# Second layer of a two-layer graph kernel: row maxima as a broadcast row, shift pairs on partition halves, last steps by row tiles

### What does this kernel compute?

```python
def _L1_gnn_ref(x, W, a, adj):
    h = jnp.einsum('bnf,fo->bno', x, W)
    s1 = jnp.einsum('bno,o->bn', h, a[:256, 0])
    s2 = jnp.einsum('bno,o->bn', h, a[256:, 0])
    e = jax.nn.leaky_relu(s1[:, :, None] + s2[:, None, :], negative_slope=0.2)
    e = e + (1.0 - adj.astype(h.dtype)[None]) * -1000000000.0
    attention = jax.nn.softmax(e, axis=-1)
    return jnp.einsum('bnm,bmo->bno', attention, h)
...
x = _layernorm(x + _L1_gnn_ref(x, L1_gnn_W, L1_gnn_a, adj), axis=-1)
```

### What was edited?

The four diagonal tiles per block (`mdiag`) become one row of 512 shifts, the same on every partition (`shift_row`). `row_max` leaves its result in `top`; TensorE spreads it with four matmuls against the identity (`spread_tops`), and ScalarE applies the leaky function while copying it (`make_shift_row`). The two shifts of a step read 64 partitions each, the first half and the second half, and are issued together. `RUNS` deals the running maxima out anew over the steps, and `row_max` and `run_transpose` move. The last two steps of the last block are summed row tile by row tile (`gat_last`); the end of the normalisation goes by the groups `LAST`, with three stores for the last block in place of two.

```diff
-            def make_mdiag(n):
-                act.wait_ge(neg_max_made, n + 1)
...
-                for t in range(NT):
-                    last = act.activation(mdiag[:, n % 2, t, :], ident[:, :], ACT.Copy, scale=neg_max[:, t:t + 1])
-                last.then_inc(mdiag_made, 1)
+            def make_shift_row(n):
+                act.wait_ge(tops_spread, n + 1)
...
+                act.activation(shift_row[:, n % 2, :], D, ACT.Prelu, alpha=SLOPE).then_inc(shift_row_made, 1)
...
-        RUNS = ((2, 3, 3, 3, 3, 2, 1, 3), (2, 2, 1, 2, 3, 2, 1, 3), (2, 2, 1, 2, 3, 2, 0, 0), (0,) * CH)
+        RUNS = ((2, 3, 3, 3, 3, 2, 0, 2), (3, 2, 2, 2, 3, 2, 0, 2), (3, 2, 2, 2, 3, 2, 0, 0), (0,) * CH)
...
-        def shifts_due(v):
-            return min(UNITS, v + 6 + min(v // 8, 2))
+        def shifts_due(k):
+            return min(NB * CH, k + 3 + min(k // CH, 1))
...
             def row_max(n):
+                G = D[:, 0:NT]
                 dve.wait_ge(run_T, n + 1 + AHEAD)
                 dve.tensor_reduce(G, D.rearrange("p (t c) -> p t c", t=NT), AX.X, ALU.max).then_inc(max_step, 1)
-                dve.scalar_tensor_tensor(neg, G, -1.0, s1, ALU.mult, ALU.subtract).then_inc(max_step, 1)
...
-                dve.scalar_tensor_tensor(neg_max[:, :], neg, SLOPE, neg, ALU.mult, ALU.min).then_inc(neg_max_made, 1)
+                dve.wait_ge(max_step, 2 * n + 1)
+                dve.tensor_tensor(top[:, :], G, s12[:, bass.ts(n, NT), 0], ALU.add).then_inc(max_step, 1)
...
-            def shift(u):
-                n, j = divmod(u // KT, CH)
...
-                pe.wait_ge(g_leaky, max(u + 1, LOGITS))
-                pe.matmul(logit(u), lhsT=onesb, rhs=mdiag[:, n % 2, :, :].rearrange("p t c -> p (t c)"),
-                          start=False, stop=True, skip_group_check=True).then_inc(g_shift, 1)
+            def spread_tops(n):
+                pe.wait_ge(max_step, 2 * n + 2)
+                for t in range(NT):
+                    last = pe.matmul(D[:, t * P:(t + 1) * P], lhsT=top[:, t:t + 1].to_broadcast([P, P]), rhs=identb[:, :],
+                                     start=True, stop=True)
+                last.then_inc(tops_spread, 1)
+
+            def shift(k):
+                n, j = divmod(k, CH)
...
+                pe.wait_ge(g_leaky, max(KT * (k + 1), LOGITS))
+                for i in range(KT):
+                    part = slice(i * DH, (i + 1) * DH)
+                    pe.matmul(logit(KT * k + i), lhsT=minus_part[part, :], rhs=shift_row[part, n % 2, :],
+                              start=False, stop=True, skip_group_check=True).then_inc(g_shift, 1)
...
+            def gat_last():
+                for q in range(NT):
+                    for k in (NB * CH - 2, NB * CH - 1):
+                        pe.wait_ge(g_rest_pool, k + 1)
+                        last = gat_part(k, q)
+                    last.then_inc(acc_done, 1)
...
+        LAST = (slice(0, 2), slice(2, 3), slice(3, 4))
...
-                sp.dma_start(out_v[NB - 1, :, half(1)], x1t[:, half(1), :]).then_inc(stored, 16)
+                    sp.dma_start(out_v[NB - 1, :, t], x1t[:, t, :]).then_inc(stored, 16)
...
             def finish_last():
...
+                    g = t - 1
+                    dve.wait_ge(last_stats, t + 1)
+                    for i in range(NT)[LAST[g]]:
+                        last = dve.bn_aggr(mv[:, i, :], st[:, i, :])
+                    last.then_inc(last_mean, 1)
...
+                for t, done in zip((2, 3), last_two):
+                    dve.wait_ge(last_rstd, t)
+                    dve.tensor_scalar(x1t[:, t, :], r1[:, t, :], mv[:, t, 0:1], rs[:, 1, t:t + 1],
+                                      ALU.subtract, ALU.mult).then_inc(done, 1)
```

More of the change, by code:

```diff
@@ L65, in adj_resnorm_kernel @@
     GLAG = 2
-    G_DVE_REST = ()
     G_LIFT = 10.0 * float(np.log(2.0))
@@ L116, in adj_resnorm_kernel @@
         shared = sb("shared", [P, NT, P], F32)
-        mdiag = sb("mdiag", [P, 2, NT, P], BF16)
+        shift_row = sb("shift_row", [P, 2, BLK], BF16)
         bo_hi, bo_lo = (shared[:, 2 * i:2 * i + 2, :].rearrange("p t c -> p (t c)").bitcast(F16)[:, 0:F] for i in range(2))
@@ L125, in adj_resnorm_kernel @@
         bo_rows = rows[:, 0, 0:F // 2].bitcast(F16)
-        ones16 = mdiag[:, 1, 0, :].bitcast(F16)
+        ones16 = shift_row[:, 1, 0:P].bitcast(F16)
         s12 = sb("s12", [P, MT, 2], F32)
@@ L134, in adj_resnorm_kernel @@
         g_lift = sb("g_lift", [P, 1], F32)
-        msm = sb("msm", [P, 2, NT], F32)
-        neg_max = sb("neg_max", [P, NT], F32)
+        top = sb("top", [P, NT], BF16)
         nmr = sb("nmr", [P, NT], F32)
@@ L154, in adj_resnorm_kernel @@
         run = kf[:, 6 * BLK:7 * BLK]
-        onesb = kf[:, 7 * BLK:7 * BLK + P // 2].bitcast(BF16)
+        minus_part = kf[:, 7 * BLK:7 * BLK + P // 2].bitcast(BF16)
         pbf = probs[:, :, :, :].rearrange("p s i c -> p (s i c)").bitcast(BF16).rearrange(
@@ L223, in adj_resnorm_kernel @@
         run_step, run_T, max_step = sem("run_step"), sem("run_T"), sem("max_step")
-        neg_max_made, mdiag_made = sem("neg_max_made"), sem("mdiag_made")
+        tops_spread, shift_row_made = sem("tops_spread"), sem("shift_row_made")
         s1_psum, s1row_made = sem("s1_psum"), sem("s1row_made")
@@ L227, in adj_resnorm_kernel @@
         g_leaky, g_shift, g_added, g_exped = sem("g_leaky"), sem("g_shift"), sem("g_added"), sem("g_exped")
-        g_rest_dve, g_rest_pool = sem("g_rest_dve"), sem("g_rest_pool")
+        g_rest_pool = sem("g_rest_pool")
         g_used, acc_done, lrz_made, acc_read = sem("g_used"), sem("acc_done"), sem("lrz_made"), sem("acc_read")
         stored, last_two = sem("stored"), [sem(f"last_tile{t}") for t in (2, 3)]
+        last_stats, last_mean, last_eps, last_rstd = sem("last_stats"), sem("last_mean"), sem("last_eps"), sem("last_rstd")
+        last_shift, last_pair = sem("last_shift"), sem("last_pair")
         AHEAD = 1
@@ L236, in adj_resnorm_kernel @@
         block = ctx.enter_context(nc.Block())
-        MAXSTEPS = 2
         MAX_AT = 6
@@ L442, in batch @@
                     store(n)
-                sp.wait_ge(ln_done[2], 1)
+                sp.wait_ge(last_pair, 1)
                 sp.dma_start(out_v[NB - 1, :, half(0)], x1t[:, half(0), :]).then_inc(stored, 16)
-                for done in last_two:
+                for t, done in zip((2, 3), last_two):
                     sp.wait_ge(done, 1)
-                sp.dma_start(out_v[NB - 1, :, half(1)], x1t[:, half(1), :]).then_inc(stored, 16)
+                    sp.dma_start(out_v[NB - 1, :, t], x1t[:, t, :]).then_inc(stored, 16)
             batch()
-            sp.wait_ge(stored, (NB + 1) * 16 + AHEAD)
+            sp.wait_ge(stored, (NB + 2) * 16 + AHEAD)
         @block.gpsimd
@@ L455, in _ @@
                 pool.sem_inc(s, AHEAD)
-            pool.memset(mdiag[:, 0, :, :], 0.0).then_inc(zeros_made, 1)
+            pool.memset(shift_row[:, 0, :], 0.0).then_inc(zeros_made, 1)
             pool.memset(ident[:, :], 0.0).then_inc(const_made, 1)
@@ L638, in _ @@
             pool.memset(Vg[:, :, 0, 0:1], 1.0).then_inc(h_ones, 1)
-            pool.memset(onesb, 1.0).then_inc(h_ones, 1)
+            pool.memset(minus_part, -1.0 / DH).then_inc(h_ones, 1)
             for h in range(2):
@@ L654, in _ @@
                 n, j = divmod(k, CH)
-                if j not in G_DVE_REST:
-                    g_rest(pool, k, g_rest_pool)
+                g_rest(pool, k, g_rest_pool)
                 if n == NB - 1 and j in LATE_RSTD:
@@ L660, in _ @@
                     normalise_late(g, t)
-            for h in range(2):
-                rstd_half(2, 0, h)
+            for g, tiles in enumerate(LAST):
+                pool.wait_ge(last_mean, g + 1)
+                pool.tensor_scalar(rs[:, 0, tiles], mv[:, tiles, 1], EPS, None, ALU.add).then_inc(last_eps, 1)
+                pool.wait_ge(last_eps, g + 1)
+                pool.tensor_tensor(rs[:, 1, tiles], rs[:, 0, tiles], mhalf[:, tiles], ALU.pow).then_inc(last_rstd, 1)
         @block.scalar
@@ L817, in gat @@
                         leaky(2 * k + 3)
-                    if not last and j == MAX_AT:
-                        make_mdiag(n + 1)
+                    if not last and j == MAX_AT + 1:
+                        make_shift_row(n + 1)
                     act.wait_ge(g_added, 2 * k + 2)
@@ L874, in _ @@
                 leaky(u)
+            make_shift_row(0)
             for n in range(1, NB):
@@ L878, in _ @@
                 gat(n)
-            normalise(2, 0, 0, x1t)
-            act.wait_ge(ln_shift[2], 2)
-            act.activation(x1t[:, 2, :], r1[:, 2, :], ACT.Identity, scale=rs[:, 1, 2:3], bias=nmr[:, 2:3]).then_inc(last_two[0], 1)
+            act.wait_ge(last_shift, 1)
+            for t in range(2):
+                last = act.activation(x1t[:, t, :], r1[:, t, :], ACT.Identity, scale=rs[:, 1, t:t + 1], bias=nmr[:, t:t + 1])
+            last.then_inc(last_pair, 1)
         @block.vector
@@ L1133, in run_max @@
```

(102 more changed lines are left out.)

### What did one profiled run look like?

The page is one execution under the profiler, slowest core; times in us unless marked ns, Lnnn a source line. Parts: engine busy times, 40 slices in busy tenths (PEclk is TensorE's granted clock), DMA queues, the critical chain, the costliest instruction groups (busy, mean ns, idle before and its releaser), DMA issues.

```text
span 474.2 us, 12537 instructions; the slowest of 8 cores (472.0 to 474.2 us)
## 1 busy us (share of the span) xinstructions
PE 436.3 (92%) x5323; PEld 321.6 (68%) x5339; DVE 400.1 (84%) x692; ACT 314.8 (66%) x391; POOL 348.4 (73%) x291
## 2 busy tenths in 40 slices
PE   6998999999999989999988999988977989999994
PEld 3564767777776766786766776757843877787883
DVE  2455889999998989899999899999988899998734
ACT  2336768886755958766949655655677687868671
POOL 1333778899798799889899788987764565656791
PEclk9899999999999999999999999999998999999999
DMA  7898500743001020401310101001010000000022
GB/s 159 182 148 141 84 2 1 118 63 47 1 3 46 1 46 3 100 14 46 46 26 1 46 3 46 1 1 47 1 46 2 1 0 1 2 1 0 1 87 92
DMA packets 17255, 19.67 MB, mean 41 GB/s; under 512 B 1328, under 2 KB 15664, under 8 KB 17200
## 3 DMA queue, kind: packets, MB, share of 16 engines
q0 software_dynamic: 7488, 8.39, 12.4%
q1 hardware_dynamic: 9168, 9.97, 7.3%
q10 hardware_dynamic: 544, 0.52, 0.4%
HBM read 23.07 MB, written 2.10 MB: 53 GB/s over the span
## 4 chain that ended last, share of the span: by engine, by line
PE 56%; DVE 22%; POOL 8%; ACT 7%; issue 5%; POOLq 0%; DVEq 0%; ACTq 0%
PE R L1451 9%; PE S L1420 9%; DVE probs L951 9%; PE S L1372 5%; POOL prest L538 5%; PE S L1577 5%; PE S L1578 5%; PE S L1579 5%; PE R L1372 5%; PE R L1447 3%; ACT probs L704 3%; PE R L1448 2%; PE R L1449 2%; PE R L1556 2%; DVE st L990 2%
## 5 line engine op out<-in xcount | busy, mean ns | idle before, releaser
L538 POOL TENSOR_TENSOR prest<-probs 128x1024 f16<-128x1024 f32 x96 | 182.8, 1918 | 40.2 <-ACT probs L704 39.9
L704 ACT ACTIVATE probs<-probs,lift 128x1024 f32<-128x1024 f32 x128 | 145.5, 1148 | 80.1 <-DVE probs L951 79.7
L951 DVE SCALAR_TENSOR_TENSOR probs<-S,limit 128x1024 f32<-128x1024 f32 x128 | 151.3, 1215 | 2.1 <-PE S L1420 1.8
L1420 PE MATMUL S<-Q,K 64*128 64x512 f16 x768 | 96.3, 378 | 10.1 <-DVE probs L951 8.8
L1447 PE MATMUL R<-V,probs 128*128 128x65 f16 x768 | 100.7, 194 | 3.7 <-DVE osb L978 1.6
L1447 PEld LDWEIGHTS R<-V,probs 128*128 128x128 bf16 x768 | 83.6, 113 | 29.6 <-issue 18.5
L1448 PE MATMUL R<-V,probs 128*128 128x64 f16 x768 | 100.6, 194 | 0.0
L1449 PE MATMUL R<-V,prest 128*128 128x65 f16 x768 | 99.4, 192 | 0.0
L1451 PE MATMUL R<-V,probs 128*128 128x65 f32 x512 | 89.7, 288 | 0.0
L1451 PEld LDWEIGHTS R<-V,probs 128*128 128x128 f32 x512 | 76.7, 190 | 0.0
L1449 PEld LDWEIGHTS R<-V,prest 128*128 128x128 f16 x768 | 72.4, 99 | 0.0
(11 more groups left out here) (202 smaller groups left out, 798.0 us busy)
## 6 DMA issues: line engine op xcount, KB each, us to landing
limit<-adj POOLq DMA_DIRECT2D x12, 512.0 KB, 11.1
xin<-x SPq DMA_DIRECT2D x4, 512.0 KB, 4.0
Q<-x1t SPq DMA_DIRECT2D x4, 512.0 KB, 2.9
probs<-x SPq DMA_DIRECT2D x2, 512.0 KB, 11.0
Q<-adj POOLq DMA_DIRECT2D x4, 256.0 KB, 4.6
out<-xTh SPq DMA_DIRECT2D x2, 512.0 KB, 3.1
xin<-x SPq DMA_DIRECT2D x2, 256.0 KB, 4.5
x1t<-x SPq DMA_DIRECT2D x1, 512.0 KB, 9.8
```

Of the source, the lines that this page charges most:

```text
L538: pool.tensor_tensor(prest[:, t % SLOTS, :, :], probs[:, t % SLOTS, :, :], pbf[:, t % SLOTS, :, :], ALU.subtract).then_inc(pool_rest_made, 1)
L704: act.activation(probs[:, t % SLOTS, :, :], probs[:, t % SLOTS, :, :], ACT.Exp, scale=1.0 / SC, bias=lift[:, 0:1]).then_inc(exped, 1)
L951: dve.scalar_tensor_tensor(probs[:, t % SLOTS, :, :], S[:, t % 2, :, :], -CLIP, limit[:, tile(t), blk(n)].unsqueeze(1).to_broadcast([P, 2, ...
L1420: last = pe.matmul(S[:, t % 2, e, :], lhsT=K[rows_e, kk, o, m * P:(m + 1) * P], rhs=Q[rows_e, n, qk * FT + o, :], start=(kk, qk) == passes ...
```

### What were the times without the change?

| what | value |
|---|---|
| time, median of 3 runs | 475.82 us (475.73 to 476.48) |
| time of the profiled execution | 475.98 us |
| its span, slowest core | 474.2 us |
| PE / DVE / ACT / POOL busy in the span | 436.3 / 400.1 / 314.8 / 348.4 us |
| a running maximum (`run_max`, L1138), mean | 751 ns |
| a mask (`g_add`, L1238), mean | 682 ns |
| a leaky tile (`leaky`, L795), mean | 676 ns |
| the second step of `row_max` (L1151), mean of three | 779 ns |

### Faster or slower?

The kernel needs nearly the same time, 0.24% more.

The changed kernel takes 477.83 us (median of 11 runs, 476.66 to 478.12), the kernel before 476.42 us in the same 11 rounds. The ratio is 1.0024, 95% interval 1.0015 to 1.0034: 0.24% of 476.42, 1.1 us slower in the middle of the interval, where 471.0 us had been forecast. The profiled execution took 477.25 us, with a span of 475.4 us against 474.2 us.

The account below looks back on a forecast made before the run. The prediction took the second layer to be bound by TensorE, with VectorE close behind. Its terms, 4.6 - 0.7 + 1.4 - 0.5 = 4.8 us saved, gave 471.0 us, range 469.0 to 473.6.

Parts of the forecast that it names:

- the price of a pair: Second layer, each step: two shifts on separate partition halves would cost 0.22 to 0.25 us, 0.18 to 0.21 less per step.
- The 4.6 us that the prediction summed for the loop: Second-layer blocks: 26.5 to 25.1, 24.9 to 24.3, 25.0 to 23.7 us, and 1.3 us saved in the last block.
- the strongest way to the other side: Loop: pairs wait for both leaky tiles with three logit banks, 0.25 us in 30 steps, 7.5 us, giving 478.5 us.
- The end: After the last matmul: summing by row tiles, with one ScalarE pass and the shift product gone, saves about 1.4 us.
- GpSimd's last remainder: At the final matmuls: needed some 2 us earlier relative to them, which may give 0.5 us back.
- The start: First shift: comes later because the maxima pass through TensorE and ScalarE, replacing four short VectorE products; 0.7 us lost.

### Why was the prediction wrong?

**The main cause: pairing the shifts on partition halves saved nothing, because the way into and out of half-array work costs what the overlap gains.** The prediction took the price of a pair, 0.22 to 0.25 us in place of 0.43, from the score matmuls of the first layer, which cost 0.125 us each. In the changed kernel the pair costs 0.42 us: a step in which nothing waits is 3.09 us long before and 3.08 after, and 2.66 where there is no shift. With the two shifts put back on all 128 partitions the kernel took 477.92 us, ratio 1.0022, beside 477.83 us, ratio 1.0024. With both on the same half of the partitions it took 485.02 us and a step 3.30 us. So the overlap is worth 0.21 us a step, and it is paid out again as 0.10 us ahead of the pair (0.20 from start to start in place of 0.11) and 0.10 behind it (0.32 in place of 0.22). The Trainium skill, "TensorEngine Tiling (Array Packing)", section Tiling Modes, says that changing the tiling mode drains TensorE. The trace agrees: the weights of the pair and those of the matmul after it are loaded only when their own matmul starts, while with two shifts on all 128 partitions these loads start 0.11 and 0.22 us ahead.

The step that failed is the transfer of a mean. The score matmuls come twelve in a row, 1.40 us for the twelve from their start to the next full-array matmul, so six pairs share one way in and out. In the changed part each pair stands alone between full-array matmuls. The 4.6 us that the prediction summed for the loop of 32 steps, 1.4, 0.6, 1.3 and 1.3 for the four blocks, rest on this saving, and it did not exist (the stretches that it took for the first three, 26.5, 24.9 and 25.0 us, are also 1.1 to 1.5 us shorter than eight steps); from the first to the last sum matmul the loop grew from 103.09 to 105.70 us. By blocks it came out 2.0 and 1.4 us longer, 0.7 shorter, and 22.86 us in place of 22.90 in the last one, the plainest test, since neither kernel has running maxima or waits there.

**What made it slower rather than equal: a new pause of 3.1 us, and a lower clock after it.** The prediction named waiting in pairs, with three logit banks, as the strongest way to the other side, with 0.25 us in each of 30 steps. It had the right wait in the wrong shape: in steady steps the pair waits for nothing. The price falls due once, when the lead of the shifts over the sums is raised by a whole step at step 8. TensorE waits 2.04 us for leaky tiles that depend on the pair just issued, then 1.09 us for accumulators. Then the granted clock is 0.50, the lower of its two levels (1.2 GHz), and for 3.0 us the sum matmuls are 0.21 us apart in place of 0.11. Steps 7 and 8 take 11.18 us in place of 6.39, 4.8 more, of which 3.4 are in step 7 and 1.4 in step 8. That the 478.5 us named for this way lie near the 477.83 measured is luck: they were counted from a saving that did not exist, by waits that did not come.

With the lead raised at step 3 instead, the long step moved there (a wait of 1.94 us) and the kernel took 477.0 us, ratio 1.0006. So the raise makes the pause. With two running maxima moved out of the way the waits only shrank from 3.13 to 2.41 us, at 477.49 us.

The pause alone does not decide the clock. In the changed kernel all eight cores have 0.83 over the 10 us around it. With the old end put back, or with the two maxima moved, the pause is there on every core, but one core of the first and three of the second keep a granted clock of 1.00 and a step 8 of 3.07 us. Their first steps are long, 5.61 us and 5.69 to 5.71 in place of 4.14, and their loop is 105.7 us all the same. With both shifts on the same half three cores kept 1.00 as well, and their first steps were 3.28 to 4.44 us, the shortest of that kernel. What decides whether the clock falls stays open.

The other steps together are 2.2 us shorter than before. Most of it is waits for leaky tiles in the kernel before, 1.20 us at the end of step 4 and 0.44 us in each of steps 12 and 20, each ahead of the first shift of a block, when ScalarE has just made the four diagonal tiles (1.28 us; the row of shifts takes it 0.60). The changed kernel has none there. In return it waits 0.72 us for accumulators in step 15. Which part of the change took the waits away was not taken apart. The kernel before raises the lead in two halves, at steps 4 and 8, and TensorE waits at neither of the two raises. How much of the 4.8 us such a raise would give back in the changed kernel was not tried.

**The end: right in kind, twice too small.** The prediction gave 1.4 us for the end by row tiles less 0.5 for GpSimd's last remainder. With the old end put back into the changed kernel it took 479.95 us, so the end is worth 2.1 us; in the traces it is 5.4 us from the start of the last matmul to the end of the span in place of 7.3. TensorE waited for no remainder: in its last 6 us before the last matmul it has no gap.

**The start: oversized.** The prediction lost 0.7 us to the longer way of the first maxima. The first mask does come later (357.25 us in place of 356.48), but the first sum starts only 0.45 us later, and 0.36 us of both was there ahead of the changed part. So the longer way costs 0.4 us at the first mask and 0.1 at the first sum.

In sum, loop, start and end: forecast -4.6 + 0.7 - 0.9 = -4.8 us; by the traces +2.6 + 0.45 - 1.9 = +1.2 us.

### What carries over to other kernels?

Half-array matmuls paid here where several pairs follow each other (twelve in 1.40 us, where twelve of 512 columns on all partitions at 0.22 us would be about 2.6, an estimate); a single pair between full-array matmuls brought nothing (0.42 us, against 0.43 for two full ones). So take the price from the distance between the neighbours on both sides and not from the mean of a long run. When work is issued ahead in larger portions, look at the place where the lead grows: one whole portion more made TensorE wait for a turn of mask and leaky tiles here, 3.1 us, and in the changed kernel the clock took 1.4 us more. When a trace of one core seems to show that a pause lowers the clock, look at the other cores and at the other kernels with the same pause. Row-tile order in the last steps is worth having where a serial end follows the sums.

### What did the runs show of the hardware?

- Entering and leaving 64-partition work cost 0.10 us each at the full clock, for a pair of 512-column matmuls: neighbours 0.52 us apart with separate halves, 0.74 with the same half, 0.54 with two full matmuls.
- A pause of TensorE of 2.0 us, a pair of matmuls and a pause of 1.1 us was followed by 3.0 us of sum matmuls at 1.2 GHz; all eight cores of the changed kernel show a granted clock of 0.83 over those 10 us. With the pause of 1.9 us moved to step 3 the clock fell on seven of eight cores (0.83 over 376 to 386 us on the core shown).
- The same pause was not always followed by a lower clock. Over 390 to 400 us one core of eight kept 1.00 with the old end, three with the two maxima moved and three with both shifts on the same half.
